# Sixteen-head attention with its scores taken twice instead of its probabilities transposed

**Profiler page.** The page is one execution under the profiler, slowest core; times in us unless marked ns, Lnnn a source line. Parts: engine busy times, 40 slices in busy tenths (PEclk is TensorE's granted clock), DMA queues, the critical chain, the costliest instruction groups (busy, mean ns, idle before and its releaser), DMA issues.

```text
span 1303.2 us, 19974 instructions
## 1 busy us (share of the span) xinstructions
PE 1078.3 (83%) x7172; PEld 874.6 (67%) x7172; DVE 796.3 (61%) x2133; ACT 527.2 (40%) x1242; POOL 298.6 (23%) x197
## 2 busy tenths in 40 slices
PE   6787888877778989898888989899988785299993
PEld 5675777766667866565565656677767665289993
DVE  3556655445676567667665676566474557289881
ACT  2223222233222257666666677011214332166661
POOL 6003222133344000000000101200000023658874
PEclk9889888989899986999999989788998886599997
DMA  8330000001000000000000000000000012267764
GB/s 225 109 142 1 1 1 1 1 30 36 1 9 1 1 1 1 2 2 1 33 2 2 3 32 7 28 1 1 1 1 17 17 50 101 81 165 200 185 135 95
DMA packets 41002, 55.95 MB, mean 43 GB/s; under 512 B 5690, under 2 KB 31164, under 8 KB 40624
## 3 DMA queue, kind: packets, MB, share of 16 engines
q1 hardware_dynamic: 32720, 45.13, 10.6%
q0 software_dynamic: 8192, 9.65, 4.7%
HBM read 39.47 MB, written 19.35 MB: 45 GB/s over the span
## 4 chain that ended last, share of the span: by engine, by line
PE 49%; DVE 11%; ACT 6%; issue 5%; POOL 1%; DMA 1%; DVEq 0%; POOLq 0%; SPq 0%; ACTq 0%
PE ring L772 26%; PE s_bank L772 9%; PE o_bank L772 5%; PE pt_bank L862 5%; PE pt_bank L772 2%; ACT prob L1263 1%; PE pt_bank L1166 1%; DVE hid_hl L1744 1%; DVE prob L1616 1%; DVE stats L1482 1%; PE ring L799 1%; DVE xT_hl L1563 1%; DVE probT L1626 1%; POOL summed L753 1%; DVE hid_hl L1753 1%
## 5 line engine op out<-in xcount | busy, mean ns | idle before, releaser
L772 PE MATMUL ring<-wide_hl,hid_hl 128*128 128x256 f32 x1344 | 184.9, 298 | 30.1 <-DVE hid_hl L1744 23.7
L772 PEld LDWEIGHTS ring<-wide_hl,hid_hl 128*128 128x128 f32 x1344 | 176.3, 204 | 37.6 <-DVE hid_hl L1744 27.4
L1263 ACT ACTIVATE prob<-prob,negmax 128x256 f32<-128x256 f32 (+3 forms) x288 | 158.9, 554 | 55.3 <-DVE negmax L1616 55.0
L862 PE MATMUL pt_bank<-ident,prob 128*128 128x128 f32 x720 | 124.9, 298 | 29.5 <-DVE probT L1626 11.7
L862 PEld LDWEIGHTS pt_bank<-ident,prob 128*128 128x128 f32 x720 | 83.0, 148 | 70.0 <-issue 33.9
L1616 DVE CUSTOM_DVE_ANT_0 prob<-s_bank,causal 128x128 f32<-128x128 f32 (+3 forms) x224 | 103.4, 483 | 38.2 <-PE s_bank L772 28.5
L772 PE MATMUL ring<-xT_hl,proj_hl 128*128 128x512 f32 x336 | 100.9, 450 | 14.0 <-DVE xT_hl L1563 13.0
L694 POOL TENSOR_TENSOR xn<-xn,rows 128x1024 f32<-128x1024 f32 x12 | 45.9, 3828 | 288.1 <-DVE xn L1500 288.1
L1228 ACT ACTIVATE xT_hl<-ring 128x512 fp32r<-128x512 f32 x64 | 36.6, 595 | 153.3 <-PE ring L799 153.2
L772 PE MATMUL ring<-xT_hl,wide_hl 128*128 128x512 f32 x384 | 95.2, 408 | 3.2 <-DVE xT_hl L1563 3.2
L772 PEld LDWEIGHTS ring<-xT_hl,proj_hl 128*128 128x128 f32 x336 | 68.8, 215 | 37.3 <-DVE xT_hl L1563 14.9
(11 more groups left out here) (231 smaller groups left out, 2144.4 us busy)
## 6 DMA issues: line engine op xcount, KB each, us to landing
qk<-in_w_rows SPq DMA_DIRECT2D x32, 512.0 KB, 4.4
slots_x<-kvm SPq DMA_DIRECT2D x20, 256.0 KB, 4.5
probT<-slots_x SPq DMA_DIRECT2D x16, 260.0 KB, 3.5
fold_raw<-in_fold_w SPq DMA_DIRECT2D x2, 1024.0 KB, 7.3
vodd<-in_L_tok_wup SPq DMA_DIRECT2D x4, 512.0 KB, 7.4
vodd<-in_L_tok_wdown SPq DMA_DIRECT2D x4, 512.0 KB, 3.8
rows<-in_top_t SPq DMA_DIRECT2D x4, 512.0 KB, 3.6
summed<-h SPq DMA_DIRECT2D x4, 512.0 KB, 2.9
```

Source lines behind the costliest of these rows:

```text
L772: return pe.matmul(out, lhsT, rhs, start=start, stop=stop, **kw)
L862: ins = pe.transpose(pt_bank[n % 2][:, kt * P:(kt + 1) * P], item_slot(u, i)[:, kt * P:(kt + 1) * P], ident[:, :])
L1263: act.activation(item_slot(u, i)[:, 0:w], item_slot(u, i)[:, 0:w], ACT.Exp, scale=-1.0, bias=negmax[:, n % 16:n % 16 + 1], accum_out=total ...
```

**Starting point.**

| what | value |
|---|---|
| time, median of three | 1303.18 us |
| profiled execution, its own time | 1305.0 us |
| profiled execution, span | 1303.2 us |
| TensorE matmul busy | 1078.3 us (83%) |
| VectorE busy | 796.3 us (61%) |
| ScalarE busy | 527.2 us (40%) |
| GpSimd busy | 298.6 us (23%) |
| 16-head stage, first scores to the last sum of the result | about 475.7 to 818 us |

**Task.**

```python
def _L0_attn_ref(x, W_key, W_query, W_value, W_proj):
    B, T, C = (4, 512, 256)
    NUM_HEADS = 16
    HEAD_DIM = 256 // NUM_HEADS
    ...
    scores = jnp.einsum('bhqd,bhkd->bhqk', q, k) * hd ** (-0.5)
    causal = jnp.tril(jnp.ones((t, t), dtype=bool))
    scores = jnp.where(causal, scores, -jnp.inf)
    weight = jax.nn.softmax(scores, axis=-1)
    out = jnp.einsum('bhqk,bhkd->bhqd', weight, v)
    ...
...
h = h + _L0_attn_ref(_layernorm(h, axis=-1), L0_attn_W_key, L0_attn_W_query, L0_attn_W_value, L0_attn_W_proj)
```

**Patch.** Scores are computed twice. The first time they lie by query rows, as before, but only their row minima are taken, in place in PSUM. The minima are negated, split into a high and a low part, transposed and kept as rows. The second time the scores lie by key rows, and a third product with a matrix of ones adds the minima of the query columns to them, in the same PSUM bank; ScalarE takes the exponential from PSUM, GpSimd sets the cells over the diagonal to zero, and the result is used as it lies to multiply the values. The values lie in groups of 32 columns for a head, 16 of the values and 16 of ones, so that the sums come out with the output. Four heads (a "quad") are summed in one bank, copied by ScalarE, transposed, divided by VectorE, and after the last quad of a batch transposed back for the output projection. The work of a quad is 12 fills of a bank; the first scores run 18 fills ahead of the second ones.

```diff
+QUADS = HEADS // 4
+FILLS = 12
+LEAD = 18
...
+def score_pieces(i):
+
+    if i < 4:
+        return [(i, 3, 0)]
+    if i < 8:
+        return [(i - 4, 2, 0), (i - 4, 0, 3 * P)]
+    return [(i - 8, 1, 0)]
+
+
+def weight_pieces(i):
+
+    if i < 4:
+        return [(i, 0, 0)]
+    if i < 8:
+        return [(i - 4, 1, 0), (i - 4, 3, 3 * P)]
+    return [(i - 8, 2, 0)]
...
 SPLIT_AFTER = {"vector": {0: [0, 1], 1: [2, 3]},
-               "gpsimd": {8: [4, 5], 9: [6, 7], 12: [8, 9, 10], 18: [11, 12], 19: [13, 14], 20: [15, 16]}}
+               "gpsimd": {8: [4, 5], 9: [6, 7], 12: [8, 9, 10], 20: [14, 15, 16]}}
+QUAD_SPLITS = {1: 11, 3: 12, 5: 13}
...
+                            pool.wait_ge(we_exped, FILLS * t + after)
+                            pool.affine_select(out=cells, in_=cells, compare_op=ALU.is_ge, fill=0.0, base=0,
+                                               pattern=[[0, 4], [1, P]], channel_multiplier=-1).then_inc(we_cut, 1)
...
+            def fill(g, i):
+
+                if i is not None:
...
+                    if i >= 2:
+                        pe.wait_ge(sc_least, i - 1)
+                if g is not None:
...
+                    if g >= 2:
+                        pe.wait_ge(we_exped, g - 1)
+                ours = weight_pieces(g % FILLS) if g is not None else []
+                ahead = score_pieces(i % FILLS) if i is not None else []
+                for x in range(max(len(ours), len(ahead))):
+                    for y in range(2):
+                        if x < len(ours):
+                            j, kt, c0 = ours[x]
+                            r = slice(32 * j, 32 * j + 32)
+                            keys = (mh_hi, mh_lo)[y][wp]
+                            out = we_bank[g % 2][:, c0:c0 + T - kt * P]
+                            mm(out, keys[r, wc, kt * P:(kt + 1) * P], mh_q[wp][r, wc, kt * P:T], y == 0, False,
+                               tile_position=(32 * j, 0))
+                        if x < len(ahead):
+                            sj, qt, s0 = ahead[x]
+                            sr = slice(32 * sj, 32 * sj + 32)
+                            keys = (mh_hi, mh_lo)[y][sp]
+                            ins = mm(sc_bank[i % 2][:, s0:s0 + (qt + 1) * P], mh_q[sp][sr, sc, qt * P:(qt + 1) * P],
+                                     keys[sr, sc, 0:(qt + 1) * P], y == 0, y == 1, tile_position=(32 * sj, 0))
+                            if y == 1 and x == len(ahead) - 1:
+                                ins.then_inc(sc_full, 1)
+                    if x < len(ours):
+                        ins = mm(out, ones_w[r, :], least_rows[(g // FILLS) % 2][r, kt * P:T], False, True, tile_position=(32 * j, 0))
+                        if x == len(ours) - 1:
+                            ins.then_inc(we_full, 1)
...
+                for j in range(4):
+                    hd, c0 = 4 * c + j, {0: j, 1: 4 + j, 3: 4 + j, 2: 8 + j // 2}[kt]
+                    n0 = {0: 0, 1: 0, 3: 3 * P, 2: 2 * P * (j % 2)}[kt]
+                    ins = mm(bank[32 * j:32 * j + 32, kt * P:T], vals[u % 2][:, kt, 32 * hd:32 * hd + 32],
+                             weights[:, c0, n0:n0 + T - kt * P], kt == 0, kt == 2, tile_position=(0, 32 * j))
+                ins.then_inc(av_full, 1)
...
                 elif s == "heads":
...
+                        for i in range(LEAD):
+                            fill(None, i)
+                            if i == LEAD - 4:
+                                heads_key((u, "m0"))
+                    for c in range(QUADS):
+                        t = (u - HEADS_FIRST) * QUADS + c
+                        for f in range(FILLS):
+                            i = FILLS * t + f + LEAD
+                            fill(FILLS * t + f, i if i < HEADS_FILLS else None)
+                            for key in fill_keys(u, c, f):
+                                heads_key(key)
...
+            def weights_exp(g):
+
+                t, f = g // FILLS, g % FILLS
+                act.wait_ge(we_full, g + 1)
...
+                act.activation(cells, bank, ACT.Exp, scale=-1.0).then_inc(we_exped, 1)
...
+            def scores_least(i):
+
+                t = i // FILLS
+                dve.wait_ge(sc_full, i + 1)
+                for j, qt, c0 in score_pieces(i % FILLS):
+                    w = (qt + 1) * P
+                    cells = sc_bank[i % 2][:, c0:c0 + w]
+                    ins = dve.tensor_tensor_reduce(out=cells, in0=cells, in1=causal[:, T - w:T], scale=1.0, scalar=3.0e38,
+                                                   op0=ALU.add, op1=ALU.min, accum_out=least[:, t % 2, j, qt:qt + 1])
+                ins.then_inc(sc_least, 1)
```

More of the change, by code:

```diff
@@ L46 @@
 LAST_LINEAR = SEQ.index((6, B - 1))
-ITEMS = {"attn": TT, "heads": HEADS * TT}
+ITEMS = {"attn": TT}
 BESIDE = [u for u in range(STEPS - 1) if SEQ[u][0] == 7]
@@ L109, in prep_keys @@
     if s == "heads":
-        keys += [f"{n}{c}" for n in "qk" for c in range(HEADS // 4)] + ["v0", "v1"]
+        keys += [f"{n}{c}" for c in range(QUADS) for n in "qk"] + ["v0", "v1"]
     if s == "linear":
@@ L119, in beside_keys, with quad_of, fill_keys, keys_lagged @@
     return nxt[:5] + turned + nxt[5:6] + [(u + 1, "gate")] + nxt[6:]
+HEADS_FIRST = 4 * B
+KEY_AT = {(0, 2): "T0", (0, 4): "T1", (0, 9): "q0", (1, 9): "k0", (1, 11): "q1", (2, 1): "k1", (2, 3): "q2", (2, 9): "k2",
+          (2, 11): "v0", (3, 1): "q3", (3, 3): "k3", (3, 9): "v1"}
+LAST_AT = {(0, 11): "y0", (1, 1): "y1", (1, 3): "z0", (1, 5): "z1"}
+def quad_of(t):
+    return HEADS_FIRST + t // QUADS, t % QUADS
+def fill_keys(u, c, f):
+    t, out = (u - HEADS_FIRST) * QUADS + c, []
+    if (c, f) in LAST_AT and same_last(u):
+        out.append((u - 1, LAST_AT[c, f]))
+    if f == 6 and t:
+        before_it, quad = quad_of(t - 1)
+        out.append((before_it, f"n{quad}"))
+    if f == 8 and t + 1 < B * QUADS:
+        after_it, quad = quad_of(t + 1)
+        out.append((after_it, f"m{quad}"))
+    if (c, f) in KEY_AT and (u + 1, KEY_AT[c, f]) in prep_keys(u + 1):
+        out.append((u + 1, KEY_AT[c, f]))
+    return out
+def keys_lagged(u, c, f, lag):
+    n = FILLS * c + f - lag
+    return fill_keys(u, n // FILLS, n % FILLS) if n >= 0 else []
+def score_pieces(i):
[10 more added lines that the diff above has]
+    return [(i - 8, 2, 0)]
+WEIGHED = {0: 0, 1: 1, 3: 2, 2: 3}
 def step_keys(u):
@@ L129, in step_keys @@
     if s == "heads":
-        end = lambda x: [(x, n) for n in ("r1", "z0", "z1")]
-        return (end(u - 1) if same_last(u) else []) + nxt[:6] + own("r0") + nxt[6:] + ([] if same_next(u) else end(u))
+        inside = [key for c in range(QUADS) for f in range(FILLS) for key in fill_keys(u, c, f)]
+        return ([] if same_last(u) else own("m0")) + inside + ([] if same_next(u) else own("n3", "y0", "y1", "z0", "z1"))
     if s == "mlp":
@@ L154, in ring_plan @@
         for key in FOLDS + prep_keys(0) if u < 0 else step_keys(u):
-            bank = 0 if u >= 0 and stage_of(u) == "heads" else 1 - bank
+            bank = 1 - bank
             plan[key] = (len(plan), bank, used[bank])
@@ L161 @@
 RING, RING_USES = ring_plan()
-BANK1_USES = next(before for order, bank, before in sorted(RING.values()) if bank and order > RING[(4 * B, "r0")][0])
 def first_item(u):
@@ L173, in groups_of @@
 def groups_of(u):
-    if stage_of(u) == "attn":
-        return [(0, 0, qt, [0]) for qt in range(TT)]
-    return [(g, e, qt, [0, 1, 2, 3]) for g in range(KD) for qt in range(TT) for e in range(2)]
+    return [(0, 0, qt, [0]) for qt in range(TT)]
 def items_of(u):
@@ L343, in tower_kernel @@
         kvm = sb("kvm", [P, 2, KD, P])
+        sums = over("sums", "kvm", [P, T])
         zeros = kvm[:, :, :, :].rearrange("p a k n -> p (a k n)")
@@ L698, in _ @@
             for u in range(STEPS):
[L699 to L704, removed]
                 if u == 3 * B + 1:
@@ L713, in _ @@
                 split_after(pool, "gpsimd", u)
+                if stage_of(u) == "heads":
+                    if not same_last(u):
+                        filled(pool, (u - 1, "z1"))
+                        for x in range(2):
+                            pool.memset(least_cols[x][:, :, :], 0.0).then_inc(odd_cleared, 1)
+                    for c in range(QUADS):
+                        t = (u - HEADS_FIRST) * QUADS + c
+                        for kt, after, first_fill, c0 in ((0, 4, 0, 0), (1, 8, 4, 0), (3, 8, 4, 3 * P), (2, 12, 8, 0)):
+                            if kt == 2:
+                                cells = weights[:, 8:10, :].rearrange("p a (x n) -> p (a x) n", x=2)[:, :, 0:P]
+                            else:
+                                cells = weights[:, first_fill:first_fill + 4, c0:c0 + P]
+                            pool.wait_ge(we_exped, FILLS * t + after)
+                            pool.affine_select(out=cells, in_=cells, compare_op=ALU.is_ge, fill=0.0, base=0,
+                                               pattern=[[0, 4], [1, P]], channel_multiplier=-1).then_inc(we_cut, 1)
```

(174 more changed lines are left out.)

198 lines of the change are left out of this document (67 added, 131 removed).

**Effect.** Slower: a run takes 4.7% more time than it did.

The changed kernel takes 1366.18 us (median of four executions, 1364.4 to 1369.06) against 1303.58 us before (one execution more than in the table of before): a ratio of 1.047, 95% interval 1.044 to 1.051, or 62.6 us more.

A forecast was written before the change was run, and what follows sets the result against it. TensorE, with the waits three engines hand each other, was taken as the bound. From 1303 us: +8 for four batches, +8 for the start, -4 for fewer waits in the last batch, giving 1315 us, range 1265 to 1385.

The forecast's parts named there:

- TensorE sets the pace: 16-head stage, steady stretch: TensorE, busy 71.5 of about 83 us a batch, with waits between three engines, sets the pace.
- The work added and removed: TensorE, per batch: second scores and small transposes added, probability transposes removed, 27 + 5 - 25 = +7 us.
- The waits: TensorE's waits for the other engines, at most 11.5 us a batch: 5 us of them go as those engines become light.
- The way to the other side: Second scores: neighbouring steps in different row groups overlap, 120 products cost 28 us instead of 40, time about 1267 us; faster 0.37.
- The start: Start of the 16-head stage: 18 lone score steps take about 15 us, VectorE the limit, some 8 us more than before.
- The clock: TensorE's clock falls while it has little to do, 0.50 early in the 16-head stage; 4 us more put on it.
- fewer wide products: 16-head stage: fewer wide products may keep TensorE's clock low for longer; no size given.

The follow-up runs named there:

- A second kernel: Changed kernel plus one overwritten 512-column product over 128 rows in each of the 18 lone first score steps: 1373.01 us, ratio 1.053 to the kernel before.

**Why the prediction was wrong.**

**The main cause.** The prediction was 1315 us, 12 us more than before; the kernel took 62.6 us more. That this lies inside the stated range of 1265 to 1385 us owes to the width of the range, as no term with a price leads there. The kernel became slower because the granted clock of TensorE in the 16-head stage fell from a mean of 0.92 to 0.69, in a stage in which TensorE is busy nearly all the time (360 of the 371 us of the four-head steps, "quads"). A second kernel, which differs only before the first quad, has the same instructions in its quads: the seventh took 20.12 us at a clock of 1.00 in the changed kernel and 24.97 at 0.73 in that one, the twelfth 22.97 at 0.78 and 18.50 at 1.00. At the rate of five such pairs, 14 to 22 us a quad for 1.00 of clock, the lost clock accounts for 47 to 74 us, an estimate. With 120 wide products added in bursts, whose results are thrown away, the mean clock of the quads rose from 0.70 to 0.84 and the kernel took 1362.7 us, no more than the 1366.2 without them.

**That TensorE sets the pace** was right. VectorE and ScalarE became light (179 and 149 us in the quads), and the time followed TensorE alone.

**The work added and removed** was put at +7 us a batch for TensorE, less 5 us of waits. At full clock this was too high: a quad at 1.00 took 19.46 and 20.12 us, so that four are 78 to 80 us, an estimate, against 83 us for a batch before at a clock of 0.96. Three steps of 512 columns with the first scores beside them took 0.86 us (717.73 to 718.59 us in the trace), not the 3 x 0.33 that the sum had. The waits were put too low: TensorE was without work for 11.5 us of a batch before and for 10.8 us of all four batches' quads after.

**The way to the other side**, that neighbouring products overlap and the 120 steps of a batch cost 28 us instead of 40, so happened in part: at 0.86 us for three they are 34 us, an estimate. It would have shown only at the old clock.

**The start** was put at 15 us for 18 lone score steps, limited by VectorE, and at 8 us more than before. It took 25.58 us; VectorE was busy for 20.68 of it, and the clock was 0.54. The first exponential came 24.0 us later than before, so this term was some 16 us too small. The work of the quads makes up for about as much: at full clock four batches are 312 to 320 us by the estimate above, where the prediction had 4 x 85 = 340. What stands over is the lost clock. The low clock in this stretch was not new: 475 to 500 us of the kernel before ran at 0.57.

**The clock** is the step that failed. The prediction said that a stage bound by TensorE pays for a low clock, set 4 us for it at the start, and named fewer wide products as a risk without a price. The 4 us do not even stand in its sum, 1303 + 8 + 8 - 4; with them it is 1319 us. It took a stretch at 0.50 as a matter of the start, where TensorE has little to do, as in the kernel before, where 558 to 641 us ran at 0.96. But in the stretch that it cited, 485 to 490 us, TensorE was busy for all 5.00 us and the clock was 0.50: the row already showed that a busy TensorE can stand at the low level. In the changed kernel the clock fell again and again, down to 0.59 for the whole first quad of the third batch (29.09 us) and 0.50 to 0.52 for the last two quads.

**What the clock goes by** stays open. It is not the number of rows alone: one more product of 512 columns in each fill of a bank, over 128 rows, left the quads' clock at 0.72, the same as one over 32 rows, and the maxima added over 128 rows left it at 0.62. Eight wide products in a row lifted it in six of the eight quads that had them, and not in the second and the last. Whether their 128 rows or their standing in a row did it is not shown, as no run had bursts over 32 rows. That the transposes of the probabilities, now gone, had held the clock up is possible and not shown either: no run put them back. Spreading the projections evenly left it at 0.71. That each low stretch has the same reason was not shown.

The Trainium skill ("TensorE: Matmul & The Clock Gate", section "What's actually happening") says that the clock is set by how busy TensorE has been of late. The profile's busy share doesn't tell the level here: with the 128-row product added to each fill, TensorE was busy for all 34.32 us of the first quad and the clock stood at 0.50.

**What to carry to other kernels.**

Where a change makes TensorE the only limit of a stage, the granted clock is a term of the sum: ask what the removed work did for it, and price the new stage at the full clock and at half. Compare equal pieces of work at different clocks in the trace; that separates the clock from the work better than any added product. Engines that became light took TensorE's idle time in the stage from 41.6 to 22.2 us here, and the lower clock took more than that back.

**What the runs showed of the hardware.**

A 512-column product over 128 rows, put alone among 32-row products, cost 0.43 us at full clock; the same over 32 rows cost 0.14 us (a quad of 19.46 us became 24.62 and 21.17 us with twelve of them). The Trainium skill ("TensorEngine Tiling (Array Packing)", section "Key Properties") says that changing the tiling mode drains TensorE; the two numbers agree with that, though they don't separate a drain from the lost overlap.

A loop made mainly of 32-row score products can stay near half clock while TensorE shows hardly any idle time: the last two quads of the changed kernel ran at 0.52 and 0.50, and TensorE was busy for 39.70 of their 40.64 us. In the kernel before, 790 to 810 us ran at 1.00 without any wide projection, with 128-row transposes, 32-row scores and value products:

```profile
790.00:810.00 20.00, 19.15 (x228) 12.76 (x230) 16.02 (x49) 16.59 (x48) 1.39 (x2) 1.00 0.01 2
```
